# Attention of a vision tower: 64x64 matmul tiles in place of block-diagonal K and V, with a new order within the slot

### What is the reference?

```python
xn = rms_norm(layernorm(h)); q, k, v = split_heads(xn @ w_qkv)      # 8 heads of 64
q, k = apply_rope(q), apply_rope(k)
attn = softmax(einsum('bhnd,bhmd->bhnm', q, k) * 64 ** -0.5)        # per image and head, 49 x 49
out = merge_heads(einsum('bhnm,bhmd->bhnd', attn, v)) @ w_out
h = h + out
h = h + ffn(layernorm(h))     # 8 experts, weights of the two best of a router softmax
```

### What does the change do?

- K and V are stored densely: `k_hi`, `k_lo` as 128x392, `v_hi`, `v_lo` with two images to a tile. The block-diagonal buffers and the memsets that zeroed them go.
- Logits and weighing run as 64x64 tiles. One phase uses the tiles on the diagonal (rows 0/columns 0 and rows 64/columns 64), the other phase the two others. Twice as many matmuls are issued.
- On ScalarE the split of K takes one instruction in place of two, that of V one in place of four; on VectorE the low part of V one in place of four; on GpSimd the low part of K one in place of two.
- The order within a slot changes on every engine: PE interleaves the phases of scores, logits and weighing with the two halves of Q's projection; ScalarE runs the exponentials of pair n-3 first; VectorE takes the low part of the values ahead of the other small work. The second spread of the router weights moves ahead of the second half of Q's projection, and the copies of the spreads move within ScalarE's slot.

```diff
...
 
 
-        k_hi = sb("k_hi", [128, PAIRS, GI, 2 * TAB], F16, two)
-        k_lo = sb("k_lo", [128, PAIRS, GI, 2 * TAB], F16, two)
-        v_hi = [sb(f"v_hi{i}", [128, GI, PAIRS, D], F16, two) for i in range(2)]
-        v_lo = [sb(f"v_lo{i}", [128, GI, PAIRS, D], F16, two) for i in range(2)]
 
 
         x_hi = [sb("x_hi0", [128, GI, TAB], F32R, two)]
...
             k_sum = sb("k_sum", [128, 2, T], F32, own)
+            k_hi = sb("k_hi", [128, PAIRS, T], F16, own)
+            k_lo = sb("k_lo", [128, PAIRS, T], F16, own)
+            v_hi = [sb(f"v_hi{i}", [128, GI // 2, PAIRS * D], F16, own) for i in range(2)]
+            v_lo = [sb(f"v_lo{i}", [128, GI // 2, PAIRS * D], F16, own) for i in range(2)]
             q_hi = sb("q_hi", [128, PAIRS, T], F16, own)
             q_lo = sb("q_lo", [128, PAIRS, T], F16, own)
             row_max = sb("row_max", [128, 2, GI], F32, own)
...
+            def halves(phase):
+                for i in range(GI // 2):
+                    for e in range(2):
+                        yield i, e, e ^ phase
+            def rows(part, width=TAB):
+                return slice(TAB * part, TAB * part + width)
+            def image(b):
+                return slice(b * N, b * N + N)
+            def keyed(i, h):
+                return slice((h * GI // 2 + i) * N, (h * GI // 2 + i) * N + N)
             def before(g, j, back):
 
                 return (g, j - back) if j >= back else (g - 1, j - back + PAIRS)
...
                         pe.wait_ge(x_lo_done, g)
-                    for swapped in range(2):
-                        if side == Q:
-                            pe.wait_ge(term_done[swapped], n + 1)
-                        elif not (known(g) and n == 0):
...
-                        hi, lo = wqk_hi[:, swapped, at:at + D], wqk_lo[:, swapped, at:at + D]
-                        to = images(psum[:, BANK_QK[swapped], :], WIDE)
-                        pe.matmul(to, hi, x_hi[odd][:, :, 0:WIDE], start=True, stop=False)
-                        pe.matmul(to, hi, x_lo[odd][:, :, 0:WIDE], start=False, stop=False)
-                        pe.matmul(to, lo, x_hi[odd][:, :, 0:WIDE], start=False, stop=True).then_inc(proj_done, 1)
+                    if side == Q:
+                        pe.wait_ge(term_done[swapped], n + 1)
+                    elif not (known(g) and n == 0):
+                        pe.wait_ge(term_done[2 + swapped], n)
+                    at = ((1 - side) * PAIRS + j) * D
+                    hi, lo = wqk_hi[:, swapped, at:at + D], wqk_lo[:, swapped, at:at + D]
+                    to = images(psum[:, BANK_QK[swapped], :], WIDE)
+                    pe.matmul(to, hi, x_hi[odd][:, :, 0:WIDE], start=True, stop=False)
+                    pe.matmul(to, hi, x_lo[odd][:, :, 0:WIDE], start=False, stop=False)
+                    if side == Q and swapped == 0 and exists(before(g, j, 3)):
+                        weigh_inputs(*before(g, j, 3))
+                    if side == Q and swapped == 1:
+                        halves_done(g, j)
+                        if exists(before(g, j, 1)):
...
+                def scores(g, j, phase):
+                    for i, e, h in halves(phase):
+                        b = 2 * i + e
+                        mm = pe.matmul(psum[rows(e, N), BANK_SCORES, keyed(i, h)], q_hi[rows(h), j, image(b)],
+                                       k_hi[rows(h), j, image(b)], start=True, stop=True)
+                    mm.then_inc((scores_half, scores_done)[phase], 1)
+                def maxima(g, j):
+                    n = PAIRS * g + j
+                    pe.wait_ge(low_k_done, n + 1)
+                    pe.wait_ge(low_q_done, n + 1)
                     pe.wait_ge(neg_done, n + 1)
-                    pe.wait_ge(low_k_done, 2 * n + 2)
-                    pe.wait_ge(low_q_done, n + 1)
                     if not (known(g) and n == 0):
                         pe.wait_ge(prob_done, 2 * n)
                     pe.matmul(psum[:, LG, 0:T], heads_r[:, :], neg_max[:, j % 2, :], start=True, stop=False)
...
-                        pe.matmul(to, k_hi[:, j, b, :], q_hi[:, j, qs], start=False, stop=False)
-                        pe.matmul(to, k_hi[:, j, b, :], q_lo[:, j, qs], start=False, stop=False)
-                        mm = pe.matmul(to, k_lo[:, j, b, :], q_hi[:, j, qs], start=False, stop=(b == GI - 1))
-                    mm.then_inc(logits_done, 1)
-                def weigh(g, j, odd):
+                def logits(g, j, phase):
+                    n = PAIRS * g + j
+                    for i, e, h in halves(phase):
+                        b = 2 * i + e
+                        to = psum[rows(e, N), LG, keyed(i, h)]
+                        pe.matmul(to, k_hi[rows(h), j, image(b)], q_hi[rows(h), j, image(b)], start=False, stop=False)
+                        pe.matmul(to, k_hi[rows(h), j, image(b)], q_lo[rows(h), j, image(b)], start=False, stop=False)
+                        mm = pe.matmul(to, k_lo[rows(h), j, image(b)], q_hi[rows(h), j, image(b)], start=False,
+                                       stop=(phase == 1 and i == GI // 2 - 1))
+                    mm.then_inc((logits_half, logits_done)[phase], 1)
+                def weigh_inputs(g, j):
                     n = PAIRS * g + j
                     pe.wait_ge(prob_lo_done, n + 1)
-                    if not (known(g) and n == 0):
-                        pe.wait_ge(log_den_done, n)
-                    pe.matmul(psum[:, DEN, 0:T], headrows[:, :], prob_hi[:, j % 2, :], start=True, stop=False)
-                    pe.matmul(psum[:, DEN, 0:T], headrows[:, :], prob_lo[:, j % 2, :], start=False, stop=True).then_inc(den_done, 1)
                     if j == 0:
                         pe.wait_ge(v_lo_done, GI // 2 * (g + 1))
...
                         pe.wait_ge(heads_done, n)
-                    for b in range(GI):
...
-                    mm.then_inc(pv_done, 1)
+                def weigh(g, j, odd, phase):
+                    n = PAIRS * g + j
+                    half = GI // 2 * N
+                    for e in range(2):
+                        h = e ^ phase
+                        for part, p in enumerate((prob_hi, prob_lo)):
+                            mm = pe.matmul(psum[rows(h), DEN, e * half:e * half + half], headrows[rows(e, N), rows(e)],
+                                           p[rows(e, N), j % 2, h * half:h * half + half], start=(part == 0), stop=(part == 1))
+                    if phase == 1:
+                        mm.then_inc(den_done, 1)
+                    for i, e, h in halves(phase):
+                        to = psum[rows(h), OUT, (e * GI // 2 + i) * N:(e * GI // 2 + i) * N + N]
+                        values_of = slice(j * D + HD * h, j * D + HD * h + HD)
+                        pe.matmul(to, v_hi[odd][rows(e, N), i, values_of], prob_hi[rows(e, N), j % 2, keyed(i, h)], start=True, stop=False)
+                        pe.matmul(to, v_hi[odd][rows(e, N), i, values_of], prob_lo[rows(e, N), j % 2, keyed(i, h)], start=False, stop=False)
...
 
+                def halves_done(g, j):
+                    if exists(before(g, j, 2)):
+                        pe.wait_ge(logits_half, PAIRS * g + j - 1)
+                    if exists(before(g, j, 3)):
+                        pe.wait_ge(weigh_half, PAIRS * g + j - 2)
                 def slot(g, j, odd):
                     out_proj = j == 3 and exists(g - 1) and not (known(g) and g > LAST)
+                    first, second, third = before(g, j, 1), before(g, j, 2), before(g, j, 3)
+                    odd3 = odd if j >= 3 else 1 - odd
                     if exists(g):
-                        project(g, j, odd, K)
+                        project(g, j, odd, K, 0)
+                        project(g, j, odd, K, 1)
                     if out_proj:
                         project_out(g - 1, 0)
                     if exists(g) and exists(v_item(g, j, odd)):
                         values(*v_item(g, j, odd))
                     if out_proj:
                         project_out(g - 1, 1)
-                    if exists(before(g, j, 2)):
-                        logits(*before(g, j, 2))
+                    if exists(second):
+                        maxima(*second)
+                        logits(*second, 0)
                     if out_proj:
                         project_out(g - 1, 2)
                     if exists(g):
-                        project(g, j, odd, Q)
+                        project(g, j, odd, Q, 0)
+                    else:
+                        if exists(third):
+                            weigh_inputs(*third)
+                        pe.ldweights(headrows[:, :], tile_position=(0, 0))
+                    if exists(third):
+                        weigh(*third, odd3, 0)
                     if j == 1 and exists(g - 3):
                         spread(g - 3, 1)
-                    if exists(before(g, j, 3)):
-                        weigh(*before(g, j, 3), odd if j >= 3 else 1 - odd)
```

(186 more changed lines are left out.)

### What does the profiler show before the change?

The page is one execution under the profiler, slowest core; times in us unless marked ns, Lnnn a source line. Parts: engine busy times, 40 slices in busy tenths (PEclk is TensorE's granted clock), DMA queues, the critical chain, the costliest instruction groups (busy, mean ns, idle before and its releaser), DMA issues. The chain is left out here.

```text
span 675.4 us, 14545 instructions
## 1 busy us (share of the span) xinstructions
PE 607.7 (90%) x4358; PEld 467.3 (69%) x4390; DVE 538.3 (80%) x882; ACT 486.0 (72%) x820; POOL 498.2 (74%) x471
## 2 busy tenths in 40 slices
PE   2599966899889898998987899999999999999997
PEld 1255535777777777777755678787878878787885
DVE  4332225798888888888866999999999999999996
ACT  0055654677767777677756688888888888888895
POOL 6231113998778787787833789898989999898996
PEclk9699986999999999999997999999999999999999
DMA  8877800000000000000003000000000000000000
GB/s 200 227 195 209 218 22 1 1 2 2 1 2 2 1 1 0 0 0 1 3 2 124 0 2 13 0 13 1 12 0 0 12 0 12 0 12 0 12 1 12
DMA packets 9219, 22.29 MB, mean 33 GB/s; under 512 B 1276, under 2 KB 2428, under 8 KB 9180
## 3 DMA queue, kind: packets, MB, share of 16 engines
q1 hardware_dynamic: 7776, 18.80, 10.2%
q10 hardware_dynamic: 1404, 2.98, 1.8%
HBM read 20.17 MB, written 1.61 MB: 32 GB/s over the span
## 5 line engine op out<-in xcount | busy, mean ns | idle before, releaser
L1275 POOL TENSOR_TENSOR hidden<-act_out 128x392 f32<-128x392 f32 x256 | 276.1, 1096 | 49.6 <-ACT act_out L1233 43.7
L1233 ACT ACTIVATE act_out<-scaled,vec 128x784 f32<-128x784 f32 x256 | 237.7, 946 | 47.6 <-POOL hidden L1275 24.0
L1170 DVE TENSOR_TENSOR scaled<-psum,scales 128x784 f32<-128x784 f32 x256 | 243.6, 969 | 14.8 <-PE psum L1106 9.3
L1125 PE MATMUL psum<-hidden,w_sb 128*128 128x392 f32 x384 | 157.0, 491 | 0.0
L1104 PE MATMUL psum<-f_hi,w_hi 128*128 (+1 forms) x256 | 144.4, 564 | 2.8 <-DVE f_lo L1161 2.2
L1106 PE MATMUL psum<-f_hi,w_lo 128*128 (+1 forms) x256 | 87.8, 343 | 0.0
L1105 PE MATMUL psum<-f_lo,w_hi 128*128 (+1 forms) x256 | 87.6, 342 | 0.0
L884 DVE TENSOR_TENSOR term<-psum,const 128x392 f32<-128x392 f32 x128 | 68.1, 563 | 19.8 <-PE psum L601 18.6
L1125 PEld LDWEIGHTS psum<-hidden,w_sb 128*128 128x128 f32 x384 | 70.3, 188 | 0.8
L1104 PEld LDWEIGHTS psum<-f_hi,w_hi 128*128 128x128 f32 x256 | 48.9, 191 | 30.0 <-DVE f_lo L1161 2.3
L1105 PEld LDWEIGHTS psum<-f_lo,w_hi 128*128 128x128 f32 x256 | 49.1, 192 | 25.8
(11 more groups left out here) (157 smaller groups left out, 1220.8 us busy)
## 6 DMA issues: line engine op xcount, KB each, us to landing
patch<-in_patches SPq DMA_DIRECT2D x28, 367.5 KB, 4.3
shifts<-in_shifted_w SPq DMA_DIRECT2D x4, 600.0 KB, 12.8
scales<-in_w SPq DMA_DIRECT2D x8, 256.0 KB, 4.7
w_sb<-in_w SPq DMA_DIRECT2D x8, 256.0 KB, 5.6
out<-result SPq DMA_DIRECT2D x8, 196.0 KB, 1.9
patch<-in_patches ACTq DMA_DIRECT2D x4, 367.5 KB, 13.3
scales<-in_w_qkv ACTq DMA_DIRECT2D x1, 768.0 KB, 24.8
const<-in_consts ACTq DMA_DIRECT2D x1, 329.5 KB, 21.4
```

Source lines behind the costliest of these rows:

```text
L1125: pe.matmul(to, w2_sb[:, c, :], hidden[:, c % HIDDEN, :], start=(c == 0), stop=False).then_inc(down_done, 1)
L1170: nc.vector.tensor_tensor(scaled[:, c % DEPTH, :].rearrange("p (i t) -> p i t", i=2), psum[:, c % DEPTH, 0:T].unsqueeze(1).broadcast_to([1 ...
L1233: nc.scalar.activation(act_out[:, c % DEPTH, :], scaled[:, c % DEPTH, :], ACT.Gelu, bias=vec[:, V_B1 + c:V_B1 + c + 1]).then_inc(gelu_done, 1)
L1275: nc.gpsimd.tensor_tensor(hidden[:, c % HIDDEN, :], act_out[:, c % DEPTH, 0:T], act_out[:, c % DEPTH, T:2 * T], ALU.add).then_inc(hidden_d ...
```

### What were the times without the change?

| what | before |
|---|---|
| time, median of 3 runs | 677.32 us (675.92 to 680.05) |
| span of the profiled execution | 675.4 us |
| execution's shares, whole span | PE 90%, DVE 80%, POOL 74%, ACT 72% |
| middle of the attention stage, 180 to 320 us | 18 slots, 7.8 us each; granted clock 1.00 |
| 0 to 100 us: PE, DVE, ACT, POOL busy | 74.5, 32.0, 41.9, 29.3 us |
| one rope product, VectorE, 128x392 from PSUM (x4 a slot) | 563 ns |
| k_hi, ScalarE, 64x392 (x2 a slot) | 540 ns |
| q_hi, ScalarE, 128x392 (x1 a slot) | 532 ns |
| q_lo, GpSimd, 128x392 (x1 a slot) | 939 ns |
| PE projections of a slot, f32r 128x400 (x12) | 1.2 to 1.4 us for each six |

### What was expected?

The prediction took PE to become the bound at about 7.3 us a slot, 0.47 us less in each of about 34 slots; the 16 us saved gave 661 us, with a range of 648 to 677 us.

### Faster or slower?

Run time went up by 3.2%.

| | before | after |
|---|---|---|
| median | 677.47 us (675.92 to 680.05, 4 runs) | 701.41 us (695.17 to 706.8, 4 runs) |
| ratio | | 1.0316, 95% interval 1.0244 to 1.0387 |
| span of the profiled execution | 675.4 us | 693.4 us |

The account below looks back on a forecast made before the run.

Parts of the forecast that it names:

- PE bound at 7.3 us a slot: Attention slots: with three other engines thinned out, PE sets the slot at about 7.3 us, against 7.8 before.
- 0.25 us a slot on the tiles: PE's logits and weighing: extra time a slot for 64x64 tiles, raising PE from 7.05 to about 7.3 us.
- The term that the prediction put at nothing: ScalarE's slot: 1.5 us less work was forecast, with no cost for the new order of its instructions.
- the low end: PE's tile cost: the lowest values, 0.15 us a slot for issue and 0.1 us for shape changes.
- the rate at which the tiles issue: PE's logits and weighing: twice as many matmuls at 14 to 20 ns add 0.15 to 0.7 us a slot.
- changes of shape: PE's slot: more changes between tile shapes were to add 0.1 to 0.2 us.
- The sum of 16 us: Whole kernel: 0.47 us less in each of about 34 slots, 16 us saved.
- PE's other work stays as it is: PE's slot: its 7.05 us of busy records were carried over, with only the tile costs added.
- the gain of the middle of the stage: Attention stage: 0.47 us less, applied to about 34 slots; first and last stage keep their times.
- the prediction's other side: PE's tiles don't overlap, issue at 30 ns or more: 8.5 us a slot, about 700 us; slower by over 1%: 0.11.

### Why was the prediction wrong?

The prediction said 661 us, with PE bound at 7.3 us a slot; the kernel took 697.7 (the median of three of its runs; 701.4 with the fourth). A gain is there: with 128x128 tiles and ScalarE's copies behind the inverse, everything else of the change (dense K and V, single split instructions, the values' low part early) takes the kernel to 662.2 us, 0.974 of before. Three costs, 35.5 us together, stand on top: 662.2 to 676.3 us by the 64x64 tiles, to 683.7 us by a hole where PE's loop branches back, to 697.7 us by ScalarE's order. The sum is one of medians from three sets of runs on chips where the kernel before took 677.5, 678.1 and 679.1 us; as ratios to the kernel before in the same set (0.9743, 0.997, 1.0085, 1.0316) the three steps are 2.3, 1.2 and 2.3% of its time.

**The main cause of the slowdown is the 64x64 tiles, with the longer loop body that they bring: 21.5 us of the 35.5 (683.7 - 662.2).** The prediction put 0.25 us a slot on the tiles, 8.5 us in all, and nothing on the loop. With 128x128 tiles alone put back, the kernel took 673.0 us, 24.7 less and 0.8% faster than before; with ScalarE's copies alone moved back it stayed at 683.7, 0.9% slower than before. (The kernels with 128x128 tiles add both heads up and so compute something other than attention; only their times count.) The price of a step depends on what else is there: ScalarE's order cost 10.9 us with 128x128 tiles (673.0 - 662.2), 14.0 in the changed kernel, and 22.1 with PE's loop written out (698.5 - 676.3), where more half clock came.

**The term that the prediction put at nothing: ScalarE's new order in one slot of four, 14.0 us (697.7 to 683.7).** The prediction counted ScalarE's time and didn't look at its order. ScalarE runs in program order, and in the second slot of each group its first instruction is now the copy of the first router spread, which PE issues as its last work of the slot before. Everything behind it waits. Here is the changed kernel, timeline of ScalarE (PE's slot begins at 187.65 us):

```profile
188.24 0.50 ACT L879 ACTIVATE scales<-psum 128x392 f32 x1 [3.60 <-PE psum L734]
188.64 0.49 ACT L861 ACTIVATE square<-psum 128x392 f32<-128x392 f32 x1
189.01 0.51 ACT L842 ACTIVATE prob<-psum 128x392 f32<-128x392 f32 x1
189.39 0.52 ACT L845 ACTIVATE prob_hi<-psum 128x392 f16<-128x392 f32 x1
189.77 0.53 ACT L853 ACTIVATE inv_den<-psum 128x392 f32<-128x392 f32 x1
```

and with the copy and the square behind the inverse (PE's slot begins at 186.10 us):

```profile
184.24 0.50 ACT L842 ACTIVATE prob<-psum 128x392 f32<-128x392 f32 x1 [1.14 <-PE psum L667]
184.63 0.49 ACT L845 ACTIVATE prob_hi<-psum 128x392 f16<-128x392 f32 x1
185.01 0.50 ACT L853 ACTIVATE inv_den<-psum 128x392 f32<-128x392 f32 x1
185.54 0.53 ACT L855 ACTIVATE inv_den<-inv_den 128x392 f32<-128x392 f32 x1
186.70 0.50 ACT L879 ACTIVATE scales<-psum 128x392 f32 x1 [0.62 <-PE psum L734]
```

The exponential (`prob`) starts 1.36 us after PE's slot begins in the one, 1.86 us ahead of it in the other: 3.2 us for an instruction of 0.5 and one of 0.49 us, since the wait of the first is passed on. The low part of the probabilities, the K products and heads_out follow on VectorE, and PE stops in the middle of Q's projection:

```profile
191.34 0.34 PE L613 MATMUL psum<-x_lo,wqk_hi 128*128 128x400 f32 x1
...
192.55 0.43 PE L620 MATMUL psum<-x_hi,wqk_lo 128*128 128x400 f32 x1 [0.88 <-DVE heads_out L961]
```

The two starts lie 1.2 us apart where 0.2 is usual. PE's slot takes 9.14 us in place of 7.54. The rest is the clock: in the profiled run of the changed kernel, half clock (1.2 GHz) began 1.1 to 1.6 us after this wait had ended, in three of these slots, for 3.4 us each. Two such slots of PE, without and with it (us, PE busy, granted clock, DMA share, GB/s):

```profile
187.65:196.79 9.14, 8.00 (x143) 1.00 0.01 2
292.39:303.01 10.62, 9.50 (x142) 0.84 0.01 2
```

That is 1.5 us a time. By the distances of the row maxima five such slots lost 1.6 us each and one, which holds only the square, 0.9 us; with three falls at 1.5 us that makes 13.4 us. The two profiled executions differ by 13.2 us (693.4 and 680.2). The same wait in earlier slots was followed by no fall, so the wait alone doesn't decide it; why some slots are hit stays open.

**The step on the 64x64 tiles, 14.2 us: the sum took the low end, and charged mostly the wrong thing.** Its terms were 0.15 to 0.7 us a slot for the rate at which the tiles issue and 0.1 to 0.2 us for changes of shape, and it took the lowest sum, a quarter of a microsecond; 0.45 was measured. The rate turned out to cost little. One phase of logits, 24 tiles, with what comes before and after (from the run with the copies behind the inverse; each row of x2 is a pair of tiles):

```profile
195.78 0.34 PE L658 MATMUL psum<-neg_max,heads_r 128*128 128x392 f32 x1
196.06 0.21 PE L665 MATMUL psum<-q_hi,k_hi 64*49 64x49 f16 x2
...
196.32 0.18 PE L665 MATMUL psum<-q_hi,k_hi 64*49 64x49 f16 x2
196.34 0.18 PE L666 MATMUL psum<-q_lo,k_hi 64*49 64x49 f16 x2
196.37 0.18 PE L667 MATMUL psum<-q_hi,k_lo 64*49 64x49 f16 x2
196.49 0.46 PE L612 MATMUL psum<-x_hi,wqk_hi 128*128 128x400 f32 x1
```

and the same place with 128x128 tiles (12 matmuls):

```profile
191.74 0.34 PE L658 MATMUL psum<-neg_max,heads_r 128*128 128x392 f32 x1
191.92 0.20 PE L665 MATMUL psum<-q_hi,k_hi 128*128 128x49 f16 x1
...
192.19 0.18 PE L666 MATMUL psum<-q_lo,k_hi 128*128 128x49 f16 x1
192.21 0.18 PE L667 MATMUL psum<-q_hi,k_lo 128*128 128x49 f16 x1
192.24 0.44 PE L612 MATMUL psum<-x_hi,wqk_hi 128*128 128x400 f32 x1
```

A pair of tiles goes every 26 ns, just as one 128x128 matmul does (weighing: about 30 against 26 ns). But the way into the tiles takes 0.28 in place of 0.18 us, and the way out 0.12 in place of 0.03. Before the change PE went to small tiles and back once a slot, for the scores; with the phases spread over the slot it goes three times (and twice in the run with 128x128 tiles, for the two halves of the scores). The whole third slot of a group, with no wait of PE in it, takes 7.14 us with tiles and 6.69 us without. The 0.45 us lie in the two phases between the projections: 0.21 in the first one of logits and 0.27 in the first one of weighing. The last stretch, where scores, logits and weighing stand side by side, takes 1.12 us with tiles and 1.10 without. Over the whole stage, from the first row maximum to the last, the two runs without the hole took 228.1 us with tiles and 214.6 without, 13.5 us in 31 slots. No run kept the tiles and placed all their phases side by side, so that the changes of shape are the cost is read from these starts and not tested by itself. The Trainium skill, TensorEngine Tiling (Array Packing), section Key Properties, says "Mode switching requires drain"; the trace fits that, with about 0.1 us at each side. The same page of the Trainium skill, under Gotcha 2, says that column tiling excludes the fast weight load; the load of a 49x64 tile took 109 ns here, that of a 128x128 tile 96 ns before, and no run shows what that alone costs.

**The loop's body was left out, 7.3 us (683.7 to 676.3, the loop written out, copies moved in both).** With twice as many matmuls for logits and weighing, PE stands still once, where its loop branches back, and waits for nothing that the profile shows. The changed kernel, timeline of PE:

```profile
244.47 0.93 PE L703 MATMUL psum<-heads_out,wo_sb 128*128 128x392 f32 x2
249.03 0.70 PE L612 MATMUL psum<-x_hi,wqk_hi 128*128 128x400 f32 x1 [3.64 <-issue]
249.52 0.54 PE L613 MATMUL psum<-x_lo,wqk_hi 128*128 128x400 f32 x1
```

The 0.54 us of the last row is half clock, where 0.35 is usual: the granted clock fell to 1.2 GHz at 247.4 us, while PE stood still, and stayed there for 6.8 us. The queue of instructions (packets, MB, share) reads before and after:

```profile
q8 instruction: 23, 0.38, 0.2%
```

```profile
q8 instruction: 45, 0.74, 0.5%
```

With the loop written out it moved nearly as much (43 packets, 0.70 MB) and there was no hole; with 128x128 tiles in the loop (24 packets) the slot at the branch took 0.4 us more than its like. So it is the branch back into a long body, not the amount of instructions. That they had to be fetched anew there is an inference from these numbers.

**The gain was put too high by about 8 us.** The sum of 16 us already held a quarter of a microsecond a slot for the tiles; with no 64x64 tiles for logits and weighing it would have been 24 us, and 17 were measured. The step that failed is that PE's other work stays as it is: the sum had PE at 7.05 us a slot without the tiles, and with 128x128 tiles and the copies moved a slot took 7.3 us with PE busy 139.5 of 140 us. Q's projection is now cut in two, with work of other shapes between the halves: in the third slot of a group the halves take 0.66 and 0.88 us where the whole took 1.22, 0.3 us a slot, by estimate 10 us in 32 slots. The sum also gave each of 34 slots the gain of the middle of the stage. Of the 17 us only 9.3 lie between the first and the last row maximum (224.0 to 214.6 us). Most of the rest lies at the start of the stage: the first row maximum comes at 111.0 in place of 118.4 us, where the kernel before also had more half clock (17 us, against 3 with the change so cut down), so not all of it can be put down to the change.

**What the prediction's other side said.** Its way to a slower kernel was tiles that don't overlap and issue at 30 ns or more, about 700 us. (Its own terms, 7.05 us of PE and 2.9 in place of 1.2, add up to 8.7 us a slot and not 8.5, so nearer 710.) The time came out near it, but not by that way: pairs of tiles overlap, and start every 26 ns.

### What carries over to other kernels?

When the order of one engine's work changes, look for each instruction that moved to the front of a slot and ask what releases it: an in-order engine passes that wait to all that follows, and two instructions of 0.5 us, moved ahead in one slot of four, cost 14.0 us here. Price small matmul tiles by how often PE changes between shapes, some 0.1 us at each side, before asking at what rate they issue; many short phases pay for that each time, and side by side they cost next to nothing more here (1.12 against 1.10 us). A change that nearly doubles the instructions in a loop's body deserves a look at PE's idle time at the branch back.

### What had not been expected of the hardware

- Two 64x64 matmuls of 49 columns on different quarters of the array started every 26 ns as a pair, the same as one 128x128 matmul of 49 columns.
- PE stood still for 3.6 us at the branch back of the longer loop body, and not when the same work was written out in a line.
- Stretches of half clock came from one run to the next in different number: the changed kernel's mean clock was 0.956 to 0.975 in its runs and its times 695 to 707 us; with tiles of 128x128 and the copies later it was 0.985 to 0.995 and 660 to 663 us.
